# A state-space layer with a quantised linear layer: another order of its head, another way to fill B, and a convolution split over three engines

### What does this kernel compute?

```python
xn = _layernorm(x, axis=-1)
x = x + ssm(xn) + ffn(xn)
# ssm, per sequence of 1024 tokens, 256 channels d, 16 states n:
xc = silu(conv4(xn) + conv_b)                    # causal depthwise convolution, 4 taps
delta = softplus(xc @ Wd.T + bd); B = xc @ Wb.T; C = xc @ Wc.T
h[d,n] = exp(-exp(log_a[d,n]) * delta[t,d]) * h[d,n] + delta[t,d] * xc[t,d] * B[t,n]
y[t,d] = sum_n h[d,n] * C[t,n]
out = (y * sigmoid(xn @ Wg.T + bg)) @ Wo.T + bo
# ffn: w = int4-rounded kernel, y = xn @ w + bias + (xn @ a) @ b
```

### Which lines change?

- 36 warm-up products instead of 27, and two more between the prefix's transposes and its convolution.
- PE transposes MAIN before the low-rank product `ab`, not after it.
- Of MAIN's convolution of channel half 0, PE does the first 256 tokens only. For the later 256, ACT lays down the last tap in `late_acc` and DVE adds the other three, after `convolve_main`. ACT's silu of that half is two instructions.
- DVE normalises the last two tiles of MAIN before `top_of_all`, and `top_of_all` writes a zero into PSUM, which the prefix scans use as their second input instead of a zero in SBUF.
- `quantise` is cut in two; the second piece, which ends with `Wff`, stands behind `main_u`.
- B of the prefix is projected in token layout (`project_bp`, `bp_tok`) behind `turn_u`; `project_bc` stands ahead of `turn_u`. `b_parts`, `pick` and their DMA are gone. `fill_b` is four float32 transposes of a repeated column of `bp_tok`.
- In PE's loop `fill_b(n+1)` stands ahead of `turn_ub(n+1, 1)`.
- All four ub tiles of state 0 are DVE's, straight from PSUM; ACT copies `u_tok` after them. Of state 1 ACT has two tiles instead of one.
- ACT loads the table of Exp ahead of the wait for `steps`.
- In state 0 DVE does start, scan, start, scan instead of start, start, scan, scan.

```diff
-    WARM_UPS = 27
-    ACT_UB = [n for n in range(1, STATE) if n % 4]
+    WARM_UPS = 36
+    ACT_TILES = [0, 2] + [1 if n % 4 else 0 for n in range(2, STATE)]
+    LATE = T // 2
...
             def silu(c, h):
-                if h == 0:
+                if c == MAIN and h == 0:
+                    act.wait_ge(conv_done, 2)
+                    nc.scalar.activation(xc[:, c, 0, 0:T - LATE], conv_ps(c)[:, 0:T - LATE], ACT.Silu,
+                                         bias=col(CONV_B, 0))
+                    act.wait_ge(late_done, 1)
+                    nc.scalar.activation(xc[:, c, 0, T - LATE:T], late_acc[:], ACT.Silu).then_inc(xc_ready, 1)
+                elif h == 0:
...
             last_taps(MAIN)
+            act.wait_ge(xt_ready[1], 1)
+            nc.scalar.activation(late_acc[:], xT_ps(MAIN, 0)[:, T - LATE:T], ACT.Identity, bias=col(CONV_B, 0),
+                                 scale=col(TAP + PAD, 0)).then_inc(late_last_tap, 1)
...
+            nc.scalar.activation(table_loaded[:, 2:3], steps[:, 0, PREFIX, 0:1], ACT.Exp)
             act.wait_ge(a_ready, 1)
             state_exps(0, 0)
             state_exps(0, 1)
-            act.wait_ge(u_turned, 1)
             for j in reversed(range(PAIRS)):
+                act.wait_ge(ub_first, 2 * (PAIRS - j))
...
+            dve.wait_ge(late_last_tap, 1)
+            for k in range(PAD):
+                s = PAD - k
+                ins = nc.vector.scalar_tensor_tensor(out=late_acc[:], in0=xT_ps(MAIN, 0)[:, T - LATE - s:T - s],
+                                                     scalar=col(TAP + k, 0), in1=late_acc[:],
+                                                     op0=ALU.mult, op1=ALU.add)
...
                 nc.vector.tensor_tensor_scan(steps[:, h, PREFIX, 1:T], prefix_delta[:, h, 0:T - 1],
-                                             steps[:, h, PREFIX, 0:1].broadcast_to([P, T - 1]), 0.0,
+                                             zero_ps.broadcast_to([P, T - 1]), 0.0,
                                              ALU.add, ALU.add).then_inc(steps_ready, 1)
...
-            quantise()
+            quantise_residual()
             prefix_steps(0)
             prefix_steps(1)
             main_u(0)
             main_u(1)
-            dve.wait_ge(b_done, 1)
...
+            quantise_rest()
...
+            dve.wait_ge(bp_done, 1)
+            nc.vector.tensor_copy(bp_tok[:], bp_tok_ps).then_inc(bp_ready, 1)
...
             def fill_b(n):
                 if n >= 1:
                     pe.wait_ge(h0_ready, HALVES * n)
-                nc.tensor.matmul(b_ps, pick[:, n:n + 1].broadcast_to([PARTS * BROWS, P]), b_parts[:],
-                                 start=True, stop=True).then_inc(b_filled, 1)
+                for tt in range(TT):
+                    ins = nc.tensor.transpose(b_ps[:, tt * P:(tt + 1) * P],
+                                              bp_tok[:, tt, n:n + 1].broadcast_to([P, P]), ident[:])
+                ins.then_inc(b_filled, 1)
...
             for n in range(STATE):
                 if n + 1 < STATE:
+                    fill_b(n + 1)
                     turn_ub(n + 1, 1)
-                    fill_b(n + 1)
```

More of the change, by code:

```diff
@@ L24 @@
 P = 128
-PARTS = 3
 ROUND = 12582912.0
@@ L470, in times_b_last @@
                     act.wait_ge(ub_turned, HALVES * (n - TOKS + 1))
-                nc.scalar.activation(ub_tok_slot(n)[:, TT - 1], u_tok[:, TT - 1], ACT.Identity,
-                                     scale=bc_tok[:, TT - 1, n:n + 1]).then_inc(ub_last_ready, 1)
+                for tt in range(TT - ACT_TILES[n], TT):
+                    ins = nc.scalar.activation(ub_tok_slot(n)[:, tt], u_tok[:, tt], ACT.Identity,
+                                               scale=bc_tok[:, tt, n:n + 1])
+                ins.then_inc(ub_last_ready, 1)
             def gate(h):
@@ L502, in _ @@
             act.wait_ge(bc_ready, 1)
-            for tt in range(TT // 2):
-                ins = nc.scalar.activation(ub_tok_slot(0)[:, tt], u_tok[:, tt], ACT.Identity,
-                                           scale=bc_tok[:, tt, 0:1])
-            ins.then_inc(ub_first_act, 1)
             times_b_last(1)
@@ L889, in _ @@
             transposes(PREFIX)
+            keep_busy(6, 2)
             convolve(PREFIX, 0)
+            transposes(MAIN)
             pe.wait_ge(rest_loaded, 16 * 3)
```

166 lines of the change are left out of this document (77 added, 89 removed).

### What did one profiled run look like?

One profiled execution on the slowest core, in us unless ns is written; L12 is line 12 of the kernel. 1 busy time (PEld: TensorE's weight loads), 2 busy tenths in 40 slices (PEclk: granted clock), 3 DMA queues, 4 the chain that ended last, 5 costly groups with the idle time before them and its releaser, 6 DMA issues.

```text
span 119.9 us, 2237 instructions; the slowest of 8 cores (115.6 to 119.9 us)
## 1 busy us (share of the span) xinstructions
PE 100.9 (84%) x541; PEld 68.4 (57%) x541; DVE 93.3 (78%) x168; ACT 78.9 (66%) x134; POOL 76.9 (64%) x102
## 2 busy tenths in 40 slices
PE   4993999999908969996988989889887977799891
PEld 1342446434208856454767757677567865687680
DVE  0068764897998097968399999999999999998541
ACT  0047526149466199199999999999999999531000
POOL 2017427821808059949999999999999999930000
PEclk9999599999995555799999999999999999999999
DMA  1898400000000000000000000000000000000005
GB/s 27 220 265 207 128 4 3 0 0 5 3 0 3 0 0 0 0 0 0 5 0 3 0 0 0 5 0 3 0 0 5 3 0 0 0 5 0 0 0 175
DMA packets 3819, 3.21 MB, mean 27 GB/s; under 512 B 976, under 2 KB 3664, under 8 KB 3808
## 3 DMA queue, kind: packets, MB, share of 16 engines
q1 hardware_dynamic: 2656, 2.26, 6.8%
q10 hardware_dynamic: 1152, 0.81, 2.6%
HBM read 2.55 MB, written 0.52 MB: 26 GB/s over the span
## 4 chain that ended last, share of the span: by engine, by line
PE 45%; issue 17%; DVE 16%; ACT 13%; DMA 5%; DVEq 1%; ACTq 1%
DVE hist L641 11%; PE banks L772 7%; PE banks L787 6%; PE banks L828 6%; ACT exps L453 5%; ACT hc_tok L463 5%; DMA cols_sb<-cols 5%; PE banks L875 5%; PE banks L861 4%; PE banks L943 3%; PE banks L850 3%; PE banks L837 2%; PE banks L759 2%; DVE exps L614 2%; PE banks L813 2%
## 5 line engine op out<-in xcount | busy, mean ns | idle before, releaser
L361 POOL TENSOR_TENSOR exps<-exps,u 128x1024 f32<-128x1024 f32 (+1 forms) x18 | 38.1, 2124 | 7.0 <-ACT exps L453 7.0
L641 DVE TENSOR_TENSOR_SCAN hist<-exps,h,banks 128x512 f32<-128x512 f32 (+1 forms) x32 | 38.1, 1233 | 0.1
L453 ACT ACTIVATE exps<-steps,a_col 128x1024 f32<-128x1024 f32 x32 | 36.8, 1259 | 0.0
L463 ACT ACTIVATE hc_tok<-banks,bc_tok 128x256 f32<-128x256 f32 x60 | 25.3, 601 | 3.6 <-PE banks L861 3.6
L614 DVE SCALAR_TENSOR_TENSOR exps<-exps,prefix_counts_sb,banks 128x512 f32<-128x512 f32 x32 | 22.7, 746 | 5.5 <-PE banks L802 4.3
L828 PE MATMUL banks<-ident_sb,ub_tok 128*128 128x128 f32 x128 | 20.5, 294 | 6.4 <-DVE hist L641 5.2
L372 POOL TENSOR_SCALAR ub_tok<-u_tok,bc_tok 128x256 f32<-128x256 f32 x48 | 22.1, 477 | 3.3 <-DVE bc_tok L715 3.3
L828 PEld LDWEIGHTS banks<-ident_sb,ub_tok 128*128 128x128 f32 x128 | 15.6, 151 | 9.6 <-issue 9.6
L875 PE MATMUL banks<-ident_sb,hc_tok 128*128 128x128 f32 x120 | 17.7, 280 | 1.6 <-ACT gate_t L477 0.8
L861 PE MATMUL banks<-ident_sb,hist 128*128 128x128 f32 x128 | 17.1, 273 | 0.2 <-DVE hist L641 0.2
L875 PEld LDWEIGHTS banks<-ident_sb,hc_tok 128*128 128x128 f32 x120 | 12.8, 141 | 7.3 <-issue 7.0
(11 more groups left out here) (104 smaller groups left out, 112.3 us busy)
## 6 DMA issues: line engine op xcount, KB each, us to landing
x_tok<-x ACTq DMA_DIRECT2D x2, 256.0 KB, 7.3
x_tok<-x SPq DMA_DIRECT2D x2, 256.0 KB, 6.0
WdT<-wd_t SPq DMA_DIRECT2D x1, 256.0 KB, 10.8
kern_sb<-kern ACTq DMA_DIRECT2D x1, 256.0 KB, 10.9
...
```

The lines of the kernel that those rows point to most:

```text
L361: nc.gpsimd.tensor_tensor(eu, eu, u[:, PREFIX, halves], ALU.mult).then_inc(eu_ready, halves.stop - halves.start)
L453: nc.scalar.activation(exps[:, n % EXPS, h].rearrange("p c t -> p (c t)"), steps[:, h].rearrange("p c t -> p (c t)"), ACT.Exp, scale=a_col ...
L463: ins = nc.scalar.activation(hc_tok[:, n % 2, tt], hT_ps[:, tt], ACT.Identity, scale=bc_tok[:, tt, STATE + n:STATE + n + 1])
L641: nc.vector.tensor_tensor_scan(hist_slot(n)[:, h, tok], decays(n, h)[:, tok], ub_ps(i)[:, tok], start, ALU.mult, ALU.add).then_inc(scanned, 1)
```

### What were the times without the change?

| | |
|---|---|
| median of 3 runs | 120.88 us (two of them 120.77 and 120.88, one 506.56) |
| profiled execution | 121.47 us |
| its span, slowest core (7) | 119.9 us |
| spans of the cores 0 to 7 | 117.6, 117.7, 117.3, 117.3, 115.8, 119.7, 115.6, 119.9 us |
| granted clock of cores 5 and 7, of the others | 0.929; 0.952 to 0.957 |
| PE busy | 100.9 us (84%), 541 instructions |
| DVE busy | 93.3 us (78%), 168 |
| ACT busy | 78.9 us (66%), 134 |
| POOL busy | 76.9 us (64%), 102 |

### What was predicted before the run?

DVE bounds the states, so gains lie ahead of state 3: 3.6 to 4.2 us up to u plus 0.5 behind it, and some tenths; 4.6 taken, giving 116.6 us, range 115.0 to 118.5.

### Faster or slower?

Faster: a run takes 3.7% less time than it did.

| | before | after |
|---|---|---|
| median (runs) | 120.84 us (4) | 116.34 us (4, 116.02 to 116.51) |
| ratio, 95% interval | | 0.9627, 0.9592 to 0.9662 |
| predicted | | 116.6 us, 115.0 to 118.5 |
| slowest core, its span | core 7, 119.9 us | core 3, 115.0 us |
| spans of the cores 0 to 7 | see above | 112.6, 112.6, 115.0, 115.0, 111.6, 114.4, 111.2, 114.4 us |

The time is inside the range and 0.3 us from the forecast. In some executions the cores of one die show a lower clock and take longer; the ratio here, and the medians and ratios of the experiments, leave those out.

What follows compares the result with a forecast made beforehand.

Steps and rivals of the forecast that it cites:

- Item 1: Head, PE: nine more warm-ups take 1.9 us, end at 11.2 and keep the clock up; 1.1 us less.
- Item 2: Head: DVE normalises the last main tokens before reading PE's maxima; its main convolution starts from 20.1, not 21.18, 1.1 earlier.
- Items 3 and 4: DVE's main convolution misses POOL's first long product, ending 23.2 to 23.8; the split's late part adds 1.5, to 24.7 to 25.3.
- Items 5 and 6: Before u on DVE: quantisation's tail moved behind u, 2.5 us less; step scans' zero from PSUM, 1.0 less.
- Item 7: From u to the states' first scan: 7.9 us at the low clock, DVE's work in PE's shade; 0.5 less.
- rival of the early clock: Clock returns before the first fills or never falls, DVE's tiles set the pace: 1.4 less, 115.2; chance 0.12.
- Item 8: From the first scan to state 3: unchanged at 14.3 us, bounds 1.5 either way.
- Item 9: In each state: four-transpose fill, ahead of the turn_ub that waits for a scan, costs nothing below 1.0 us.
- rival of POOL in the way: DVE loses to POOL wherever it can, or the PSUM zero brings nothing: 1.8 more, 118.4; chance 0.14.
- rival of PE-bound states: Clock falls in the states; transposes alone take PE 6.2 us a state against DVE's 3.88: about 147; chance 0.04.

Runs made afterwards that it cites:

- a_nolate: The changed kernel without the split, PE doing all 512 tokens of MAIN's convolution of half 0; 115.53 us, ratio 0.9526 to the kernel before.
- e_keepwarm: The changed kernel with products on the unused `warm` added in PE's waits, nothing else; 113.88 us against 116.00 for the unedited kernel of its set.
- e_gate_early: Changed kernel with tail behind bp_tok's copy and products in PE's waits, plus both gate products and second tanh moved; 111.21 us, ratio 0.9225 to before.
- e_ub_first: The changed kernel with turn_ub(n+1, 1) ahead of fill_b(n+1) again in PE's loop, the fill still four transposes; 117.41 us, ratio 0.9693 to before.

### Why was the prediction right, and which of its steps missed?

By marks on the slowest cores (7 before, 3 after):

| mark | before | predicted | after |
|---|---|---|---|
| main convolution on DVE | 21.18 | 20.1 | 19.98 |
| its end | 25.51 | 23.2 to 23.8 | 23.2 |
| L, the late part's end | | 24.7 to 25.3 | 24.8 |
| u ends | 36.04 | 31.8 to 32.4 | 31.85 |
| first scan | 44.51 | near 40 | 39.18 |
| state 3 starts | 58.83 | 54.2 | 54.02 |
| state 15 starts | 105.53 | 100.8 | 99.89 |
| end of the span | 119.9 | 115.3 | 115.0 |

- Item 1: half right. The clock stayed up in the head, but the warm-ups ended at 12.47, not 11.2, so the transposes began 0.9 us later than before; of the 1.1 us some 0.2 was left. The 1.9 us for nine products was a fair price (27 took 7.4 to 8.9 us on the eight cores, 36 took 9.3 to 10.8), but it was added to core 7's 7.56, one of the shortest. The cores whose 27 products ended first are the two that lost their clock; in the changed kernel, with 36, the slowest are those whose products end last.
- Item 2: right number, wrong reason. DVE's last prefix tap ended at 18.05, even before the 18.4 of the prediction. But ACT did not follow it: it waited for PE's prefix convolution until 17.94 and then did both silus and the last tap without a pause. That convolution was late because the warm-ups were. The main transposes (17.68) were ready when ACT came to them.
- Items 3 and 4: right; one short operation met POOL (0.62), the late part took 1.65 for 1.5 expected, and the split alone gives nothing and may cost something (a_nolate). It paid only beside five products that nobody reads ahead of turn_u.
- Items 5 and 6: their sum reached u as predicted (4.2 us less in all). Each is worth more than its term once the rest is in place, since both keep DVE clear of POOL and so PE's wait for u short: undone alone they cost 5.9 and 3.45 us, the low clock on PE behind u included, where 2.5 and 1.0 stood in the sum.
- Item 7 is the step that failed, though its sum came close. It took turn_u and the sixteen products at the low clock (1.8 and 3.3 us) and put DVE's tail, bc_tok and ub tiles in their shade. The clock was still up, they took 1.06 and 1.93, and DVE became what the first fill waited for (1.88 us of idle time on PE). DVE's own part was longer too, 4.7 us from u to the copy of bp_tok and not 4, as Wff met POOL. From u to the first scan there were 7.33 us, not 7.9. That is part of the rival of the early clock, and e_keepwarm shows what that rival is worth when it comes true to the end: 2.1 us, not 1.4, since the gate's products gain too. No run undoes item 7 alone, that is, puts the prefix's B back into rows, so its gain stands on the marks.
- Item 8: 14.84 us, for 14.3, inside its bounds; the clock was low from the first fill to 45. On the cores where it was back by 40.7 the same stretch took 13.0. e_gate_early shows what item 8 named but left as it was, the gate's chain: 2.3 us.
- Item 9: right that the fill costs nothing there; it missed that the same order takes away a short wait that DVE had had before, 0.83 us in twelve states, and what the old order would have cost with this fill, 2.2 us (e_ub_first).
- The end: the same 11.9 us from state 15's start to the last addition as before; then 3.2 us to the end of the span, before 2.5. That is not the change's doing. The last stores of 128 KB took 2.3 to 2.7 us to land on cores 0 to 3 and 1.8 to 1.9 on cores 4 to 7, in both kernels, and the slowest core was 7 before and 3 after.
- Of the rival of POOL in the way, 0.4 us came in item 3 (0.62 for 0.22) and 0.9 on Wff (1.65 for 0.75). The rival of PE-bound states did not come. The Trainium skill ("TensorE: Matmul & The Clock Gate", Part 4: PE-mode transpose) has the full clock not engage for transposes; from 57.92 to 101.7 PE did nothing else, at 1.00, so the measurement decides against that rule here.

The sum came out right because errors of both signs met: item 7's 0.6 and the states' 0.8 us on one side, item 8's 0.5 and the end's 0.7 on the other. None of the four was foreseen: that the forecast is 0.3 us off, and not a whole microsecond or more, is luck.
